# Pathway rows gathered early through DRAM, and sorted rows scattered one per slot

### What is the reference?

```python
def _L1_cond_ref(x, pathway_ids, compartment_ids, time_steps, scale_type, ...):
    h = _ln(x, pw_g[pathway_ids], pw_b[pathway_ids])     # the pathway gather: 125 rows, scale and shift
    h = _ln(h, cp_g[compartment_ids], cp_b[compartment_ids])
    ...
    return _mlp_ln(cat, int_W1, int_b1, int_W2, int_b2, int_g, int_be)

def _L1_ffn_ref(x, router_w, w_gate, w_up, w_down):      # E = 8, K = 2, HID = 256
    top_w, top_i = lax.top_k(softmax(x @ router_w.T), K)
    ...
    y = (silu(x @ w_gate) * (x @ w_up)) @ w_down         # for each token, its two experts, weighted
x = x + _L0_ffn_ref(_L0_cond_ref(x, ...), ...)
x = x + _L1_ffn_ref(_L1_cond_ref(x, ...), ...)
```

### What does the change do?

The gathers for `pathway` leave layer 1. `gather(c)` fetches one tile of 128 rows (1 KB each) in slots 3 to 6 of each 16, for all 8 blocks, into one of two row buffers; SP stores it to a table `pw_rows` in DRAM, and `load_pathway(b)` brings a block's 4 tiles back with one plain DMA where `fetch` stood. `sort_due` issues one scatter a slot over 8 slots (for blocks 3 and 7, the last of a group, two a slot over 4 as before). `spread_results` stands in front of `rows` and the sorts in a slot. Each `clear` becomes 15 pieces, and SP's orders are paced by the slot loop from slot 0.

```diff
+GATHER, CLEAR, CLEARS = 3, 8, 15
...
-        def fetch(b, half):
+        def gather(c):
             w.wait_ge(loaded["tok"], 16)
-            if b > 0:
-                w.wait_ge(*pn_pool.at(b - 1, "shifted"))
-            for j in (2 * half, 2 * half + 1):
-                c = TILES * b + j
-                e.indirect_dma_start(pw[:, j, :], None, ins["pw"], bass.IndirectOffsetOnAxis(
-                    ap=tok_ids[:, c:c + 1].bitcast(U32), axis=0)).then_inc(pw_loaded[b], 16)
+            if c >= 2:
+                w.wait_ge(pw_stored[c % 2], 16 * (c // 2))
+            e.indirect_dma_start(pw_row[c % 2], None, ins["pw"], bass.IndirectOffsetOnAxis(
+                ap=tok_ids[:, c:c + 1].bitcast(U32), axis=0)).then_inc(pw_gathered[c % 2], 16)
...
+        def sort_due(b, n):
+            if b % GROUP < GROUP - 1:
+                sort(b, n)
+            elif n < TILES:
+                sort(b, 2 * n)
+                sort(b, 2 * n + 1)
...
+            b, k = block_at(g, GATHER, TILES)
+            if b >= 0:
+                gather(TILES * b + k)
             if g == MLP:
                 tables_zeroed()
-            if g == TABLES:
-                w.wait_ge(*outs_pe.at(NBLK - 1, "outs"))
-                fetch(0, 0)
-                fetch(0, 1)
             cond_due(g, PN, pathway)
-            cond_due(g, CHOOSE, rows)
-            for j in range(TILES):
-                cond_due(g, SORT + j, lambda b: sort(b, j))
-            for half in range(2):
-                if g - PN - 1 - half in COND_AT[:-1]:
-                    fetch(COND_AT.index(g - PN - 1 - half) + 1, half)
             t = tile_at(g, 4)
             if t >= 0:
                 spread_results(t)
+            cond_due(g, CHOOSE, rows)
+            for n in range(2 * TILES):
+                cond_due(g, SORT + n, lambda b: sort_due(b, n))
...
+        def store_pathway(c):
+            w.wait_ge(pw_gathered[c % 2], 16 * (c // 2 + 1))
+            e.dma_start(pw_rows[c], pw_row[c % 2]).then_inc(pw_stored[c % 2], 16)
+
+        def load_pathway(b):
+            for k in range(2):
+                w.wait_ge(pw_stored[k], 16 * (TILES // 2) * (b + 1))
+            if b > 0:
+                w.wait_ge(*pn_pool.at(b - 1, "shifted"))
+            e.dma_start(pw, pw_rows[TILES * b:TILES * (b + 1)].rearrange("t p d -> p t d")).then_inc(pw_loaded[b], 16)
...
+        for g in range(END):
+            if g < TABLES and g % 16 == 0 and g // 16 + 4 < NBLK:
+                load_x(g // 16 + 4)
+            if g % 16 >= CLEAR and 8 * (g // 16) + g % 16 - CLEAR < 2 * CLEARS:
+                clear(8 * (g // 16) + g % 16 - CLEAR)
...
+            b, k = block_at(g, GATHER, TILES)
+            if b >= 0:
+                store_pathway(TILES * b + k)
+            if g == TABLES:
+                w.wait_ge(*outs_pe.at(NBLK - 1, "outs"))
+                load_pathway(0)
...
+            if g - PN - 1 in COND_AT[:-1]:
+                load_pathway(COND_AT.index(g - PN - 1) + 1)
```

More of the change, by code:

```diff
@@ L343, in build @@
     dest = at(R, 1, "dest", [P, 2 * MTILES], U32)
+    pw_row = [at(J, 0, "pw_row0", [P, 2 * P]), at(O, 0, "pw_row1", [P, 2 * P])]
     parts = several(GROUP, O, 1, "parts", [P, 2, TILES, P])
@@ L347, in build @@
     sorted_rows = [nc.dram_tensor(f"sorted{k}", (SORTED_ROWS, ROW), F32, kind="Internal").ap() for k in range(2)]
+    pw_rows = nc.dram_tensor("pw_rows", (NBATCH, P, 2 * P), F32, kind="Internal").ap()
     planes = nc.dram_tensor("planes", (PAD_ROWS + 2 * NTOK, P), F32, kind="Internal").ap()
@@ L356, in build @@
     ids_loaded = [semaphore(f"ids_loaded{k}") for k in range(2)]
+    pw_gathered = [semaphore(f"pw_gathered{k}") for k in range(2)]
+    pw_stored = [semaphore(f"pw_stored{k}") for k in range(2)]
     pw_loaded = [semaphore(f"pw_loaded{k}") for k in range(NBLK)]
@@ L1942, in tables_zeroed @@
             e.memset(bias_raw, 0.0).then_inc(*tab_zeroed.up(0, "bias"))
[L1944 removed]
+        def gather(c):
             w.wait_ge(loaded["tok"], 16)
[L1946 to L1951 removed]
+            if c >= 2:
+                w.wait_ge(pw_stored[c % 2], 16 * (c // 2))
+            e.indirect_dma_start(pw_row[c % 2], None, ins["pw"], bass.IndirectOffsetOnAxis(
+                ap=tok_ids[:, c:c + 1].bitcast(U32), axis=0)).then_inc(pw_gathered[c % 2], 16)
         def pathway(b):
             w.wait_ge(*norm_act.at(b, "n1z3"))
[L1955 removed]
+            w.wait_ge(pw_loaded[b], 16)
             if b > 0:
@@ L1970, in rows, with sort @@
                 "p (t k) -> p t k", k=2)).then_inc(*rows_pool.up(b, "dest"))
-        def sort(b, j):
-            w.wait_ge(rows_zeroed[b // GROUP], 16)
+        def sort(b, n):
+            j, k = divmod(n, 2)
+            w.wait_ge(rows_zeroed[b // GROUP], 16 * CLEARS)
             w.wait_ge(*rows_pool.at(b, "dest"))
@@ L1977, in sort @@
             w.wait_ge(*weights_dve.at(b, "w1"))
-            for k in range(2):
-                e.indirect_dma_start(sorted_rows[b // GROUP], bass.IndirectOffsetOnAxis(
-                    ap=pos[b % 2][:, k, j:j + 1], axis=0), yx[b % 2][:, j, k, :], None).then_inc(rows_written[b], 16)
+            e.indirect_dma_start(sorted_rows[b // GROUP], bass.IndirectOffsetOnAxis(
+                ap=pos[b % 2][:, k, j:j + 1], axis=0), yx[b % 2][:, j, k, :], None).then_inc(rows_written[b], 16)
+        def sort_due(b, n):
[4 more added lines that the diff above has]
+                sort(b, 2 * n + 1)
         def spread_results(t):
@@ L2039, in load_ids, with clear @@
             e.dma_start(ids[b % 2], ins["ids"][:, b * BLK:(b + 1) * BLK]).then_inc(ids_loaded[b % 2], 16)
-        def clear(group):
+        def clear(part):
+            group, k = divmod(part, CLEARS)
             w.wait_ge(*zeroed.at(0, "row"))
             n = SORTED_ROWS // P
-            e.dma_start(sorted_rows[group].rearrange("(p n) d -> p n d", n=n),
-                        zero_row.unsqueeze(1).broadcast_to([P, n, ROW])).then_inc(rows_zeroed[group], 16)
+            m = n // CLEARS
+            e.dma_start(sorted_rows[group].rearrange("(p n) d -> p n d", n=n)[:, m * k:m * (k + 1), :],
+                        zero_row.unsqueeze(1).broadcast_to([P, m, ROW])).then_inc(rows_zeroed[group], 16)
         def load_experts(n):
@@ L2094, in _ @@
         e.dma_start(tok_ids, ins["tok_ids"]).then_inc(loaded["tok"], 16)
[L2095 to L2108, removed]
+        load_x(2)
+        load_x(3)
+        for g in range(END):
[3 more added lines that the diff above has]
+                clear(8 * (g // 16) + g % 16 - CLEAR)
+            if g == MLP - 10:
+                w.wait_ge(*keys_pe.at(NBLK - 1, "keys"))
+                e.dma_start(pm64, ins["pm64"]).then_inc(loaded["pm64"], 16)
+                e.dma_start(pm32, ins["pm32"]).then_inc(loaded["pm32"], 16)
+            b, k = block_at(g, GATHER, TILES)
[4 more added lines that the diff above has]
+                load_pathway(0)
+                e.dma_start(p2, ins["p2"]).then_inc(loaded["p2"], 16)
+                load_ids(0)
+                load_ids(1)
+            if g - PN - 1 in COND_AT[:-1]:
+                load_pathway(COND_AT.index(g - PN - 1) + 1)
             if g == PARTS - 1:
```

### Where does the old version spend its time?

How to read it: one execution, slowest core, us unless ns; L and a number is a source line. 1 busy time by engine, 2 the same in 40 slices (tenths; PEclk the granted TensorE clock), 3 DMA queues, 4 the chain that set the end, 5 groups by cost and what they waited for, 6 DMA issues and landing times.

```text
span 913.4 us, 12673 instructions
## 1 busy us (share of the span) xinstructions
PE 716.5 (78%) x3283; PEld 527.4 (58%) x3283; DVE 630.4 (69%) x1800; ACT 543.8 (60%) x1555; POOL 534.4 (59%) x489
## 2 busy tenths in 40 slices
PE   2122988999999999997999898767675875769991
PEld 1021766777777778775776776545453543546561
DVE  4788877889888898898887876746862533412432
ACT  5423443687877777775676876577663533436661
POOL 4927597784957839567653638425626445455552
PEclk9999999999999999999999999978896878979996
DMA  7799669920000000000100001511122111115425
GB/s 219 220 144 144 68 94 145 149 32 1 13 1 0 1 1 6 1 1 0 58 13 23 24 13 47 176 39 41 55 56 65 36 48 52 48 59 154 121 77 155
DMA packets 72486, 59.35 MB, mean 65 GB/s; under 512 B 5728, under 2 KB 65280, under 8 KB 72288
## 3 DMA queue, kind: packets, MB, share of 16 engines
q1 hardware_dynamic: 66336, 44.97, 27.1%
q0 software_dynamic: 6080, 13.58, 4.4%
HBM read 29.08 MB, written 29.44 MB: 64 GB/s over the span
## 4 chain that ended last, share of the span: by engine, by line
PE 47%; DVE 22%; issue 9%; POOL 8%; ACT 6%; another core or an unknown queue 5%; DMA 1%; SPq 1%; POOLq 0%; DVEq 0%; ACTq 0%
PE bank L626 6%; PE bank L627 6%; PE bank L867 5%; PE bank L633 5%; PE bank L544 5%; POOL av_l L1922 4%; PE bank L887 3%; DVE z_l L1167 2%; PE bank L615 2%; ACT terms L1731 2%; PE bank L685 2%; PE bank L687 2%; PE bank L686 2%; DVE osum_l L1048 1%
## 5 line engine op out<-in xcount | busy, mean ns | idle before, releaser
L1928 POOL TENSOR_TENSOR zl_l<-z_l,zh_l 128x512 fp32r<-128x512 f32 x128 | 166.5, 1305 | 120.0 <-ACT zh_l L1681 119.8
L1731 ACT ACTIVATE terms<-bank,w_out_l 128x128 f32<-128x128 f32 x512 | 164.5, 501 | 82.6 <-PE bank L687 66.1
L1922 POOL TENSOR_TENSOR av_l<-sc_l,kd_l 128x512 f32<-128x512 f32 x124 | 150.8, 1248 | 36.6 <-ACT sc_l L1624 31.6
L626 PE MATMUL bank<-zh_l,wqkvhi_l 128*128 128x512 f32 x384 | 154.3, 402 | 2.3 <-ACT qT_l L1690 2.3
L627 PE MATMUL bank<-zh_l,wqkvlo_l 128*128 128x512 f32 x384 | 151.9, 396 | 0.0
L1985 POOL DMA_INDIRECT planes<-res_l,dest_l x78 | 76.3, 978 | 79.5 <-ACT res_l L1848 38.4
L633 PE MATMUL bank<-zl_l,wqkvhi_l 128*128 128x512 f32 x384 | 112.8, 402 | 4.2 <-POOL zl_l L1928 4.2
L1167 DVE TENSOR_TENSOR z_l<-x0T_l,bank 128x512 f32<-128x512 f32 x128 | 87.0, 680 | 34.0 <-PE bank L615 28.6
L1485 DVE TENSOR_TENSOR hp_l<-sg_l,bank 128x256 f32<-128x256 f32 x78 | 32.6, 419 | 105.5 <-ACT sg_l L1836 72.7
L1681 ACT ACTIVATE zh_l<-z_l 128x512 fp32r<-128x512 f32 x128 | 85.7, 669 | 25.4 <-PE bank L633 20.1
L1048 DVE TENSOR_REDUCE osum_l<-av_l 128x32 f32<-128x512 f32 x128 | 82.7, 677 | 11.9 <-POOL av_l L1922 11.6
(11 more groups left out here) (289 smaller groups left out, 1545.7 us busy)
## 6 DMA issues: line engine op xcount, KB each, us to landing
sorted<-zero_row SPq DMA_DIRECT2D x2, 8775.0 KB, 65.7
xs_l<-sorted SPq DMA_DIRECT2D x78, 65.0 KB
parts_l<-planes SPq DMA_DIRECT2D x16, 256.0 KB
w_ff_l<-in_w_ff SPq DMA_DIRECT2D x8, 384.0 KB, 3.9
xT_l<-in_xT SPq DMA_DIRECT2D x8, 256.0 KB, 4.1
x<-in_x_tok SPq DMA_DIRECT2D x1, 2048.0 KB, 9.9
ids_l<-in_ids SPq DMA_DIRECT2D x8, 256.0 KB
out<-x SPq DMA_DIRECT2D x8, 256.0 KB
```

The source lines that it names most:

```text
L626: e.matmul(bank[i], wqkv[0][:, k, i, :], zh[n % RING], start=k == 0, stop=False)
L1731: e.activation(terms[four // 2][:, :, n % 8], ob[:, col(i)], ACT.Copy, bias=0.0, scale=w_out[b % 2][:, j, n:n + 1]).then_inc(*out_act.up(b ...
L1922: e.tensor_tensor(dst, p, v, ALU.mult).then_inc(*av_made.up(av_count(b, n)[0], "av"))
L1928: e.tensor_tensor(zl[n % RING], z[n % 3], zh[n % RING].bitcast(F32), ALU.subtract).then_inc(*z_split.up(n, "z"))
```

### How long did it take before?

| what | value |
|---|---|
| median of 3 runs | 910.94 us |
| the runs | 910.65 to 914.58 us |
| span of the profiled execution | 913.4 us (no time of that execution stands beside it) |
| PE busy | 716.5 us, 78% |
| DVE busy | 630.4 us, 69% |
| POOL busy | 534.4 us, 59% |
| indirect DMAs issued by POOL | 174 (32 gathers, 64 sorts, 78 results) |

### Did it help?

The kernel now needs 2.9% less time.

The changed kernel takes 885.27 us (median of 4 runs, 882.63 to 887.32), the kernel before 910.8 beside it: ratio 0.9706, 95% interval 0.9679 to 0.9733. The forecast was 879, its range 862 to 903. The profiled execution took 886.26 us with a span of 884.4, against a span of 913.4 before: 29.0 us, where the steps had summed to 32. The medians differ by 25.5: the span of before was itself 2.6 us over its median, that of after 0.9 under.

The account below looks back on a forecast made before the run. PE's signals reach other engines late when POOL issues more than some six indirect DMAs without a gap. +2 - 2 - 11 - 21 = -32 us off the median 910.9 gives 879, range 862 to 903.

Parts of the forecast that it names:

- Layer 0: 32 added gathers of 1.27 us behind `split_z`, mostly covered by PE's slack: +2 us, bounds 0 to +6.
- The third rival: Layer 0: the pair of row buffers is too short, gathers hold `split_z`, kernel slower, 927 us at 10.8 us; chance 0.07.
- SP's queue: `clear` pieces and the loads queued behind them are covered: 0 us; without cover 8 us for each of 8 blocks.
- Slots 120 to 127: POOL issues one sort a slot, without gathers, beside the last splits: -2 us, at most 3.1.
- Blocks 1 to 3: 568 to 680 us: runs of issues shorten without gathers, waits shrink: -5, -2.5 and -3.5, together -11 us, bounds 0 and -14.
- Blocks 4 to 6: 680 to 792 us: one result and one sort a slot; two thirds of 33 us gained, -21, bounds -10 and -33.
- Block 7: 792 to 812 us: keeps two sorts and a result in each of 4 slots, nothing changes behind 812: 0 us.
- What would show it: Signs expected in the profile after: unknown-queue pieces, periods of blocks 5 and 6, PE's clock, layer 0 period, block 7.
- first rival: Spacing alone is not enough, a result and a sort back to back still delay PE: -16 us, some 895; chance 0.17.
- The second rival: Late signals have another cause (low clock, PE itself), POOL's issues are off the path: 911 us; chance 0.08.
- The fourth: All late signals go and PE's clock rises to its full level: -14 and -33, 862 us; chance 0.08.
- The rule weighed in the prediction: Engine and DMA ports of SBUF are apart, so a DMA and a compute operation can't slow each other; spacing returns nothing.

Follow-up runs that it names:

- the spacer: Changed kernel plus a POOL tensor_tensor nothing needs behind each sorted-row issue: in blocks 1 and 7, 884.34 us; in blocks 1 and 4 to 6, 880.32 us.

### Why was the prediction right, and where it was not?

**Layer 0: +2 forecast, 0 measured.** `pathway` of block 2 starts at 543.9 before and 543.8 after. The gathers cost POOL what was said (4.06 us of busy time a block), and PE's slack took up the 0.31 us. The third rival (the row buffers too short) is refuted here: a gather lands in 2.8 us by the page, 0.6 above the forecast, and none waits over 0.2.

**SP's queue: 0, and 0 it was, with wrong terms.** By the page a piece of a `clear` lands after 15.2 us, not 4.4, a load of x after 7.8, not 4.1, and the 512 KB of `load_pathway` after 3.7, not 8; the DMA share of layer 0's stage is 0.58. The cover that the prediction named, a block's 58 us, holds it all.

**Slots 120 to 127: -2 forecast, +0.7 measured** (580.8 to 581.5 at `pathway` of block 3). The wait on POOL did go. PE's waits from 543.8 to 581 us, before and after (total, times, longest):

```profile
PE bank L633 <- POOL zl_l L1928: 2.8, 3, 1.9
...
PE bank L620 <- DVE z_l L1172: 3.4, 1, 3.4
```

But one wait on DVE came in its place, and the granted clock from 545 to 568 us is 0.93 for 1.00. The forecast had taken the wait for gain without asking what PE would wait for next; why DVE is late there was not followed up.

**Blocks 1 to 3: -11 forecast, -8.4 measured** (7.7 in all at POOL's first issue for block 4, and 0.7 lost above). Block 1 was put at -5 and gave -3.2: eight sorts run on end there, and a wait of 5.21 stays (at 590.44 in the chain shown above). The step that a run ends earlier by its gathers and takes its wait along was right in kind; the spacer shows that the rest of that wait was POOL's as well.

**Blocks 4 to 6: -21 forecast, -23.5 measured** (11.0, 6.5 and 6.0 by the periods). Forecast for blocks 5 and 6 was a period of 24 to 27 us; they take 26.5 and 27.9. The clock in them was to be above 0.85; it is 0.94 and 0.82.

**Block 7 and behind: 0 forecast, +2.2 measured** (31.2 us ahead at block 7's first issue, 29.0 at the end). The result in front lets that first issue, a result, start before the sorts: by block 7's first sort (792.3 and 763.69) the lead is 28.6 us, near the 29.0 at the end.

**What failed** is a claim of "What would show it": no unknown-queue piece over 3 us between 640 us and block 7's sorts. There are three, up to 7.49. The step behind it, that some six issues in a row are free and each slot's pair would be under that, is wrong: where the results are ready, the slots' pairs follow each other on end (eight issues from 674.52 to 684.45), and the first late signal comes after four. The runs give no count to trust. In the kernel before, the run that the prediction did not count, from 725.38, has its first piece on the chain only at 739.40, eleven issues on. With half the issues one piece of 6.17 us is still there. What stands is the order of the ratios: eight in a slot, pairs with the result behind them, one a slot, one and a pause (0.9902, 0.9864, 0.9706, 0.9618). The denser POOL's issues, the longer the time; the sums of pieces on the chain do not follow this strictly (20.1 us with pairs, 22.5 with one a slot). And the loop slows itself until POOL pauses, which the prediction had called self-regulating. So its first rival was half right, on the mechanism (pairs still delay PE), and wrong on the price: in the starved stretches shown PE idles 10.5 us where it idled 24.0. That the sum came within 3 us of the span's gain is in part luck: the two thirds for blocks 4 to 6 were taken and not worked out, and the terms missed by 2 to 3 us each, both ways.

The second rival, another cause, is refuted by the same issues dealt out in three ways (all eight in a slot 906.1, one a slot 885.27, one a slot and a pause 880.32). The fourth, all late signals gone, did not come, and what it would have given is not shown: with the spacer the pieces are gone from blocks 1 and 4 to 6 for a gain of some 5 to 8 us (880, not 862), but the spacer itself takes 20 us of POOL's time. What stands on the chain of blocks 4 to 6 then is PE with 39.3 us and DVE with 31.7 of 81.7.

The rule weighed in the prediction (the Trainium skill, "SBUF — State Buffer", "SBUF: two separate sides") keeps its ground where it speaks, on data: half the bytes changed nothing. It does not reach the issue itself, which in these runs delays what other engines get from PE.

### What carries over to other kernels?

When engines idle on a release that no instruction explains, look at what POOL does just then: where it issues indirect DMAs one behind the other, deal them out over slots that hold other work, and a pause of useful or even useless POOL work behind each pair can pay for itself. Measure the gain by the periods and by PE's idle time, for the chain's share of such waits can stay as it is while the time falls. And where a slot holds less work than its issues take, as in block 7 here, dealing them out only moves the wait.

### What did the runs show of the hardware?

- PE's signals come late while POOL issues indirect DMAs densely: DVE's copy began 5.3 us after the multiply it waited for. Each row quoted with such a release reads a bank that PE has written.
- The number and spacing of the issues count, not their bytes: half the width left 21.1 of 22.5 us of waits, half the issues 6.2, a POOL operation of 0.62 us behind every second one none, one of 0.21 us 15.9 (all in blocks 4 to 6). Behind every issue, in block 1, an operation of 0.21 us was enough.
- Where the signal stays in between is open. The Trainium skill, "Perfetto Trace Analysis", "Tensor Engine Instruction (MATMUL, LD_WEIGHTS)", says that a matmul's end in the profile is computed, and that its signal goes out only when the bank has acknowledged the writes and must then spread to the engines. No run here tells which of these steps waits, or for what; nor whether it is POOL's issuing or the transfer of the issue's rows that holds it up.
